# Routing with its statistics inside and a reordered entry; linear attention with banks by kind

**Trace summary.** The page is one execution under the profiler, slowest core; times in us unless marked ns, Lnnn a source line. Parts: engine busy times, 40 slices in busy tenths (PEclk is TensorE's granted clock), DMA queues, the critical chain, the costliest instruction groups (busy, mean ns, idle before and its releaser), DMA issues. The chain is left out here.

```text
span 3471.6 us, 48615 instructions
## 1 busy us (share of the span) xinstructions
PE 2820.5 (81%) x16340; PEld 2057.5 (59%) x16340; DVE 1773.3 (51%) x2690; ACT 1730.4 (50%) x3845; POOL 1597.2 (46%) x1408
## 2 busy tenths in 40 slices
PE   4888888888864599999956887778778537999998
PEld 2444444444433488888835555555555426888887
DVE  6999999999973111111026666666666620111110
ACT  4888888888746211111126556655766561111111
POOL 4888988988854311111106535543554261111111
PEclk8999999999996799999977988788889758999999
DMA  4672222222225421221024134323522272131110
GB/s 146 174 183 92 74 68 74 71 69 69 74 75 201 174 72 69 93 100 69 15 83 124 73 111 135 110 77 110 147 85 90 73 250 103 70 123 70 70 71 15
DMA packets 162074, 343.12 MB, mean 99 GB/s; under 512 B 16712, under 2 KB 110347, under 8 KB 153633
## 3 DMA queue, kind: packets, MB, share of 16 engines
q1 hardware_dynamic: 142656, 289.09, 26.1%
q0 software_dynamic: 17920, 50.50, 4.3%
q10 hardware_dynamic: 1248, 0.31, 0.0%
HBM read 228.92 MB, written 115.12 MB: 99 GB/s over the span
## 5 line engine op out<-in xcount | busy, mean ns | idle before, releaser
L660 POOL TENSOR_TENSOR ssm_hh<-ssm_hh,ssm_crep 128x1024 f32<-128x1024 f32 x256 | 605.3, 2367 | 123.8 <-DVE ssm_hh L821 119.3
L821 DVE TENSOR_TENSOR_SCAN ssm_hh<-ssm_Ad,ssm_slot 128x1024 f32<-128x1024 f32 x256 | 584.3, 2283 | 20.6 <-DVE ssm_slot L815 0.5
L398 PE MATMUL ssm_yps<-ssm_hh,ssm_diag 128*128 128x512 f32 x1024 | 503.6, 597 | 12.4 <-POOL ssm_hh L660 12.3
L534 ACT ACTIVATE ssm_vT<-ssm_xn,ssm_BT 128x256 f32<-128x256 f32 x960 | 407.6, 495 | 0.0
L388 PEld LDWEIGHTS ssm_slot<-g_ident,ssm_vT 128*128 128x128 f32 x2048 | 231.1, 142 | 292.6 <-DVE ssm_hh L821 152.5
L388 PE MATMUL ssm_slot<-g_ident,ssm_vT 128*128 128x128 f32 x2048 | 298.8, 280 | 90.7 <-DVE ssm_hh L821 58.7
L524 ACT ACTIVATE ssm_Ad<-ssm_delta,ssm_negA 128x1024 f32<-128x1024 f32 x256 | 293.9, 1148 | 136.5 <-DVE ssm_hh L821 128.3
L1899 POOL TENSOR_TENSOR gla_Fr<-gla_Fr,gla_later 128x512 f32<-128x512 f32 x256 | 323.7, 1295 | 76.4 <-DMA gla_Fr<-gla_frow 76.4
L1171 ACT ACTIVATE f1e_h<-f1e_psH 128x512 f32<-128x512 f32 x160 | 95.6, 597 | 492.7 <-PE f1e_psH L1139 492.7
L1171 ACT ACTIVATE f2e_h<-f2e_psH 128x512 f32<-128x512 f32 x160 | 95.6, 597 | 491.8 <-PE f2e_psH L1139 491.8
L815 DVE SCALAR_TENSOR_TENSOR ssm_slot<-ssm_Ad,ssm_slot 128x1024 f32<-128x1024 f32 x256 | 309.7, 1210 | 25.3 <-PE ssm_slot L388 21.1
(11 more groups left out here) (326 smaller groups left out, 4487.8 us busy)
## 6 DMA issues: line engine op xcount, KB each, us to landing
ssm_crep<-ssm_crows SPq DMA_DIRECT2D x128, 512.0 KB, 3.7
gla_Fr<-gla_frow SPq DMA_DIRECT2D x64, 1024.0 KB, 4.7
slots<-g_zero SPq DMA_DIRECT2D x54, 771.0 KB, 7.7
f1e_rows<-slots SPq DMA_DIRECT2D x40, 514.0 KB, 10.2
f2e_rows<-slots SPq DMA_DIRECT2D x40, 514.0 KB, 10.2
f1w<-in_W SPq DMA_DIRECT2D x16, 1024.0 KB, 7.8
f2w<-in_W SPq DMA_DIRECT2D x16, 1024.0 KB, 7.9
g_xres<-in_x SPq DMA_DIRECT2D x8, 1024.0 KB, 11.8
```

The source lines that it names most:

```text
L398: last = nc.tensor.matmul(yps[:, c, h * HALF:(h + 1) * HALF], diag[:, k, :], hh[t % RING][:, h * HALF:(h + 1) * HALF], start=(n == 0), sto ...
L534: ins = a.activation(vT[N % 2][:, q, :], xn[b % 2][:, q, :], ACT.Copy, scale=BT[b % 2][:, q % 2, q // 2, n:n + 1])
L660: p_.tensor_tensor(hh[t % RING][:, :], hh[t % RING][:, :], crep[N % 3][:, :], ALU.mult).then_inc(s_hc, 1)
L821: v.tensor_tensor_scan(hh[t % RING][:, :], Ad[t % 3][:, :], slot[t % 2][:, :], 0.0, ALU.mult, ALU.add).then_inc(s_h, 1)
```

**Starting point.**

| what | us |
|---|---|
| median of 3 runs (lowest to highest) | 3468.12 (3465.16 to 3470.78) |
| the profiled execution's own time, its span | 3473.43, 3471.6 |
| PE / DVE / ACT / POOL busy in the whole span | 2820.5 / 1773.3 / 1730.4 / 1597.2 |
| window 1790 to 2735, the linear attention: PE / DVE / ACT / POOL busy | 741.07 / 600.76 / 585.12 / 470.32 |
| granted TensorE clock in that window | 0.86 |
| one sequence of it, from one set of norm roots on ScalarE to the next | 2033.34 to 2152.49 |
| in that sequence: first decay tile starts, the last tiles end | 2072.75, about 2143.8 |
| window 2746 to 2773, first group of the second routing: PE / DVE / ACT / POOL busy | 14.68 / 17.50 / 12.87 / 0.00 |
| window 2773 to 2801, second group: DMA share, GB/s | 0.69, 226 |

**Reference program.**

```python
x = x + ssm(_layernorm(x))
x = x + ffn(_layernorm(x))
x = x + gla(_layernorm(x))
x = x + ffn(_layernorm(x))

def ffn(x):                      # 8 experts, cap = 1.25 * tokens / 8
    t = x.reshape(-1, D)
    probs = softmax(t @ Wr); idx = argmax(probs); pmax = max(probs)
    onehot = one_hot(idx, E)
    pos = sum(cumsum(onehot, 0) * onehot, -1) - 1      # place in the expert's queue
    kept = pos < cap
    h = relu(einsum('ecd,edf->ecf', rows of each expert, W1))
    eout = einsum('ecf,efd->ecd', h, W2)
    return where(kept, eout[slot], t) * where(kept, pmax, 1)

def gla(x):                      # 16 heads of 16 features
    q, k, v = silu(x @ Wq.T), silu(x @ Wk.T), silu(x @ Wv.T)
    f = log_sigmoid(x @ Wf.T); k = k / norm(k)
    S = exp(f[t]) * S + outer(k[t], v[t]); o[t] = q[t] @ S      # over the tokens
    o = o * sigmoid(x @ Wg1.T @ Wg2.T)
    return layernorm(o) * ln_w @ Wo.T
```

**Modification.** The norm statistics of a routed layer move into the routing program, where VectorE computes them ahead of the first norms; SyncE issues the layer's loads there, and the barrier of a program without counters that need a start value is left out. ScalarE waits for the residual's factors only ahead of the residual. The third group's norms are split around the second group's arithmetic, and the fourth group's norms come ahead of the third group's arithmetic.

In the linear attention each kind of chunk product has a bank: scores 0 to 3, turned q and k 4, the inner product and its turning back 5, state products 6, the next sequence's preparation 7. VectorE's products signal the bank's counter themselves. Preparation pieces move on TensorE ahead of the previous chunk's products, one `turn_x` per chunk; the turning back goes ahead of the state product `U`, on VectorE too. The next sequence's first four norms come at the end of its predecessor's projections.

```diff
-        self.nc.all_engine_barrier()
+        if self.ordinary:
+            self.nc.all_engine_barrier()
...
-def norm_stats(nc, g, tag):
...
+                for out, src in k.loads:
+                    sp.dma_start(out, src).then_inc(s_k, 16)
+                for q in range(2):
+                    load_expert(sp, dram, w1[q], w2[q], s_w[q], q)
...
+                a.preload_act_table_set("natural_log_exp_and_others")
+                a.wait_ge(s_ve, 1)
+                a.activation(y0[:, :], ve[:, :], ACT.Ln).then_inc(s_ln, 1)
+                a.wait_ge(s_ln, 1)
+                a.activation(y0[:, :], y0[:, :], ACT.Exp, scale=-0.5).then_inc(s_y0, 1)
                 a.wait_ge(s_k, k.loaded)
-                a.wait_ge(s_one, 2)
...
                     copy_x(n, 1)
+                    a.wait_ge(s_one, 2)
                     a.wait_ge(s_xn, (n + 1) * U)
...
-                def norm(n):
-                    for h in (2 * n, 2 * n + 1):
-                        if h >= RING:
-                            v.wait_ge(*scattered(h - RING))
+                def stats():
+                    st, mean, rstd = g.st, g.mean, g.rstd
+                    dm, yy = r1, mb
+                    v.tensor_tensor(dm[:, :], st[:, :, 1], st[:, :, 4], ALU.subtract).then_inc(s_rs, 1)
...
+                    v.scalar_tensor_tensor(ve[:, :], ve[:, :], 1.0 / D, dm[:, :], ALU.mult, ALU.add).then_inc(s_ve, 1)
+                    v.memset(tot[:, :, :], 0.0).then_inc(s_rs, 1)
+                    v.wait_ge(s_y0, 1)
...
+                def norm(n, ts=range(4)):
                     for j in range(4):
-                        for t in range(4):
+                        for t in ts:
                             i = n * U + j + 4 * t
+                            h = 2 * n + t // 2
+                            if h >= RING and j == 0 and t % 2 == 0:
+                                v.wait_ge(*scattered(h - RING))
...
+                stats()
                 norm(0)
...
-                for n in range(NG):
-                    group(n)
-                    if n + 2 < NG:
-                        norm(n + 2)
+                group(0)
+                norm(2, (0, 1))
+                group(1)
+                norm(2, (2, 3))
+                norm(3)
+                group(2)
+                group(3)
...
-        for out, src in k.loads:
-            nc.sync.dma_start(out, src).then_inc(s_k, 16)
-        for q in range(2):
-            load_expert(nc.sync, dram, w1[q], w2[q], s_w[q], q)
-        norm_stats(nc, g, tag + "n_")
-        route(nc, g, dram, tag + "r_", slots, dst, s_fill, k, s_k)
...
+    def released(self, it, name):
+
+        q, before = self.use(it, name)
+        return self.free[q], before + 2
...
-        pieces = {1: prepared[0:2], 2: prepared[2:4], 3: prepared[4:6], 4: prepared[6:7], 6: prepared[7:9]}
-
-        def chunk_plan(pieces):
+        wide = range(8)
+        early = {0: ["x0"], 1: ["x1"], 2: ["x2"], 3: ["x3"], 4: ["g1"], 5: ["zf"], 6: ["FT0"]}
+        late = {2: ["g0"], 6: ["FT1"]}
+
+        def chunk_plan(early, late):
             plan = []
             for c in range(C):
                 if c + 1 < C:
-                    plan += [f"T{c + 1}"]
-                plan += [f"S{c}{r}" for r in range(HG)]
+                    plan += [(f"T{c + 1}", 4)]
+                plan += [(f"S{c}{r}", r) for r in range(HG)]
+                plan += [(n, 7) for n in early.get(c, [])]
                 if c:
-                    plan += [f"t{c - 1}", f"i{c - 1}"]
+                    plan += [(f"t{c - 1}", 5), (f"i{c - 1}", 6)]
+                if c:
+                    plan += [(f"o{c - 1}", 5)]
                 if c + 1 < C:
-                    plan += [f"U{c}"]
-                plan += pieces.get(c, [])
-                if c:
-                    plan += [f"o{c - 1}"]
-            return plan + [f"t{C - 1}", f"i{C - 1}", f"o{C - 1}"]
-
-        banks = Banks(m, prepared + project0, chunk_plan(pieces) + project1, chunk_plan({}) + sum(output, []), B - 1)
+                    plan += [(f"U{c}", 6)]
+                plan += [(n, 7) for n in late.get(c, [])]
+            return plan + [(f"t{C - 1}", 5), (f"i{C - 1}", 6), (f"o{C - 1}", 5)]
+
+        banks = Banks(m, by_turn(prepared + project0 + tail, wide), chunk_plan(early, late) + by_turn(project1 + tail, wide),
+                      chunk_plan({}, {}) + by_turn(sum(output, []), wide), B - 1)
...
-                        pe.wait_ge(e_A.sem, e_A.after(b, c * G + G - 1))
+                        for r in range(HG):
+                            pe.wait_ge(*banks.released(key, f"S{c}{r}"))
...
+                        if key is not Banks.LAST:
+                            if c < 4:
+                                turn_x(b + 1, key, c)
+                            elif c == 4:
+                                narrow(b + 1, key, 1)
+                            elif c == 5:
+                                turn_z(b + 1, key)
+                            elif c == 6:
+                                sum_f(b + 1, key, 0)
                         if c:
                             intra(c - 1)
                             inter(c - 1)
+                        if c:
+                            turn_back(c - 1)
                         if c + 1 < C:
                             pe.wait_ge(*banks.emptied(key, f"U{c}"))
                             bank = banks.of(key, f"U{c}")
@@ -1662,18 +1664,10 @@
                                                         v2[:, c * D + q * P:c * D + (q + 1) * P], start=True, stop=True)
                             last.then_inc(banks.full_sem(key, f"U{c}"), 1)
                         if key is not Banks.LAST:
-                            if c in (1, 2):
-                                turn_x(b + 1, key, 2 * c - 2)
-                                turn_x(b + 1, key, 2 * c - 1)
-                            elif c == 3:
+                            if c == 2:
                                 narrow(b + 1, key, 0)
-                                narrow(b + 1, key, 1)
-                            elif c == 4:
-                                turn_z(b + 1, key)
                             elif c == 6:
-                                sum_f(b + 1, key)
-                        if c:
-                            turn_back(c - 1)
...
                             last.then_inc(e_D.sem, 1)
+                        if key is not Banks.LAST:
+                            if c == 3:
+                                narrowed(b + 1, key, 0)
+                            elif c == 7:
+                                summed_f(b + 1, key, 1)
                         if c:
                             copy_intra(c - 1)
                         if c + 1 < C:
                             copies(b, key, c + 1)
                         if key is not Banks.LAST:
-                            if c in (1, 2):
-                                turned_x(b + 1, key, 2 * c - 2)
-                                turned_x(b + 1, key, 2 * c - 1)
-                            elif c == 3:
-                                narrowed(b + 1, key, 0)
+                            if c < 4:
+                                turned_x(b + 1, key, c)
+                            elif c == 4:
                                 narrowed(b + 1, key, 1)
-                            elif c == 4:
+                            elif c == 5:
                                 log_sigmoid(b + 1, key)
                             elif c == 6:
-                                summed_f(b + 1, key)
+                                summed_f(b + 1, key, 0)
...
+                    if more:
+                        inverse_root(b + 1)
+                        norm_x(b + 1, key, range(4))
...
                         v.tensor_tensor(o1[c % 2], hv(banks.of(key, f"i{c}")[:, 0:D]), eF[:, c * H:(c + 1) * H].unsqueeze(2).broadcast_to([P, H, HD]),
-                                        ALU.mult).then_inc(t8.sem, 1)
-                        v.wait_ge(t8.sem, t8.count() + 1)
-                        v.sem_inc(banks.free_sem(key, f"i{c}"), 1)
...
+                        v.wait_ge(*banks.released(key, f"i{c}"))
                         turned, t1 = banks.of(key, f"o{c}"), o1[c % 2]
-                        v.tensor_tensor(t1, t1, turned[:, :].rearrange("p (h k) -> p h k", k=HP)[:, :, 0:HD], ALU.add).then_inc(t8.sem, 1)
-                        v.wait_ge(t8.sem, t8.count() + 1)
-                        v.sem_inc(banks.free_sem(key, f"o{c}"), 1)
+                        v.tensor_tensor(t1, t1, turned[:, :].rearrange("p (h k) -> p h k", k=HP)[:, :, 0:HD], ALU.add).then_inc(banks.free_sem(key, f"o{c}"), 1)
+                        v.wait_ge(*banks.released(key, f"o{c}"))
...
-                                            ALU.mult).then_inc(e_A.sem, 1)
-                            v.wait_ge(e_A.sem, e_A.after(b, n))
-                            v.sem_inc(banks.free_sem(key, f"S{c}{r}"), 1)
```

(129 more changed lines are left out.)

4 lines of the change are left out of this document (2 added, 2 removed).

**Outcome.** The kernel now needs 2.4% less time.

The changed kernel takes 3382.59 us (median of 4 runs, 3381.75 to 3384.99) against 3466.64 us for the kernel before in the same comparison: a ratio of 0.9761, interval 0.9743 to 0.9778, that is 84 us less. The profiled spans are 3381.6 and 3471.6 us, 90 us apart, with almost the same work in them.

What follows compares the result with a forecast made beforehand. The prediction took ScalarE as the busiest chain in the attention's chunk stage and looked for the waits that end last. It summed 70 us (attention) + 30 us (routing) = 100 us, so 3468 - 100 = 3368 us, range 3330 to 3412 us.

Steps and rivals of the forecast that it cites:

- ScalarE's 90.1 us of waits for preparation pieces: Linear attention's chunk stage: ScalarE stands still preparing the next sequence; about 7/8, 79 us, can go, 70 us counted.
- a bank of its own, with the early issue: Linear attention: an own bank for preparation, issued ahead of the previous chunk's products, should remove most of ScalarE's waits.
- the attention's 70 us: Linear attention: gain counted from ScalarE's shorter waits for the next sequence's preparation, 70 of 100 us in all.
- the single bank for turned q and k: Linear attention: this one bank was expected to return some of the removed waiting; no size of its own.
- the routing's 30 us: Two routed layers: 17 us gained in each, 34 us, with perhaps 4 us taken by more simultaneous transfers.
- 4 us for more simultaneous transfers: Routed layers: more transfers at the same time were expected to take back perhaps 4 us.
- The start: Start of each routed layer: 7 us from statistics, loads and barriers off the path, 4 us from ScalarE's earlier first copies.
- The 8.11 us: Routing: read as VectorE's wait for the statistics, part of the basis for counting 7 us.
- The first idle gap of GpSimd: Routing: GpSimd's scatter idles 7.65 us while norms wait for ring space; this gap should close, 6 us.
- The feared stall: Attention, strongest way to slower: TensorE stalls on shared banks, 2 us over 64 chunks, 128 us, 3496 us; slower: 0.03.

**Why the prediction came near, and where it was wrong.**

**The main cause.** Nearly half of the 84 us is the routing: with the changed routing alone the kernel took 3423.66 us, 38.8 us less than the kernel before beside it (1.2%). In the trace its first scatter comes 13.3 us sooner, as the statistics, the loads and a barrier no longer stand ahead of the norms and ScalarE's copies no longer behind the residual's factors; splitting the third group's norms lets the second group scatter 4.3 us sooner (second layer). The other half is the attention, and there the early place of the next sequence's preparation on TensorE, ahead of the previous chunk's products: with banks dealt in turn, putting these pieces back behind the state product raised the time from 3357.96 to 3453.78 us, and ScalarE's waits for them came to 123.8 us.

**Right: which waits end.** The prediction took 79 us of ScalarE's 90.1 us of waits for preparation pieces to be removable and counted 70 us. After the change the trace lists 3.3, 2.1 and 0.8 us of them, and the chunk stages of seven sequences take 429.2 and not 496.3 us.

**Wrong: what ends them.** The prediction held that a bank of its own, with the early issue, does it. The bank is not needed: with the early order and banks in turn the kernel took 3357.96 us, 25 us less than with banks by kind. A piece issued straight after the scores is not behind products that wait for ScalarE, and the bank that it gets in turn has been read long before: before the change TensorE waited 82.5 us ahead of these pieces for banks that ScalarE gives back, and with the early order and banks in turn not at all. Whether own banks help pieces at the old place was not run.

**Wrong in size: the attention's 70 us.** The chunk stages alone lost 67.1 us, but the attention only 49.4 us. The step that failed is that a gain on ScalarE's chunk stage was passed to the end of the kernel unpriced: over seven sequences the stretch from the last decay tile to the norm roots grew from 60.8 to 85.2 us. Most of this is the mask of the next sequence on GpSimd: it starts when that sequence's decay sums are in DRAM and back, and now falls on the short steps with which VectorE makes the finished sequence's moments. With the mask held back these stretches took 62.8 us, and the kernel 3372.87 us. The shared banks delay the last products too: the second half of the decay sums waits for the copy of the first and goes ahead of the last scores, for which VectorE waits 3.59 us in one sequence. Issued behind the scores, these sums left stretches of 56.8 us; but that moved the mask as well, into the projections, which grew by 33.5 us, and the kernel took 3391.41 us. So how much of the longer ends the shared banks make by themselves is not separated. The prediction had named the single bank for turned q and k as a place where time returns, without a price of its own, and had not seen the mask at all.

**Mis-sized: the routing's 30 us.** It was 34 us less 4 us for more simultaneous transfers, and measured 19.3 + 20.9 = 40.2 us in the trace. The start was taken at 11 us a layer, 7 for the statistics and 4 for ScalarE's copies, and gave 13.3 us, 7.8 until the norms begin and 5.4 behind. (The 8.11 us read as a wait for the statistics were VectorE's idle time ahead of them.) The first idle gap of GpSimd between two groups' scatters was to give 6 us and gave 4.3 us, because the scores of the second group were late: VectorE waited 15.60 us for them. Later gaps and the way to the experts gave 3.4 us that were not counted. No row had shown the 4 us for transfers, and no such loss showed: from the last group's first scatter to the experts' first load the second layer took 28.4 us, 28.8 before.

**Luck in the sum.** 100 us were predicted and 84 us measured (89.6 us by the stages of the traces). The routing gave 10 us more than counted and the attention 21 us less, so the two misses cancel in part, and the total came nearer than its terms.

**The feared stall** of TensorE on shared banks, priced at 2 us in every chunk and 128 us in all, exists and is far smaller. TensorE waits 26.5 us, in 30 waits, for the bank of turned q and k (12.7 us in 7 waits before) and 13.5 us, in 16 waits, for the preparation bank. VectorE feels it in its wait for scores: 62.1 us in 20 waits, 12.7 us before and 10.0 us with banks in turn. Twelve of the 20 waits, 2.6 to 5.9 us each and 50.8 us together, are in the fourth and the eighth chunk of six sequences, whose scores follow a piece issued late on the preparation bank.

**Open.** The 25 us between banks by kind and in turn are 15.3 us less in the chunk stages and 34.3 us less in the ends, against 25.0 us more in the projections. The granted clock of TensorE in one chunk stage was 0.79 before (2072 to 2144 us), 0.84 after (2040 to 2101 us) and 0.93 with banks in turn (2034 to 2093 us); what of the gain is the clock and what the waits was not separated. The parts of the routing were not run one by one.

**What to carry to other kernels.**

On an engine that works in order, ask first what stands ahead of a piece of side work, and only then which buffer it has: having it ahead of products that wait for another engine was worth 96 us here with buffers in turn, while buffers by kind cost 25 us with the same order. Follow a gain to the end of its loop: an engine that finishes sooner meets the next stage's work at another moment, and a mask that had stretched mainly one VectorE step, by about 1 us, fell on a chain of short steps and stretched three.

**What the runs showed of the hardware.**

A short VectorE step beside a running GpSimd pass can take about as long as one of the pass's instructions. On 8 elements per partition a step took 0.17 us alone. Beside the mask, whose four instructions took 4.92 us in all, four steps in a row took 1.18 to 1.20 us each, so a chain of four waited four times. Not every step waits: between two such steps one `tensor_tensor` took 0.15 us in the changed kernel. The Trainium skill, "SBUF — State Buffer", section "Who interferes with whom", says that VectorE and GpSimd share a port pair which whoever issues first holds for the whole instruction, and that VectorE needs it in its two-port modes (`tensor_scalar` can enter them) or with two SBUF inputs beside a GpSimd instruction that reads SBUF. The trace agrees for `tensor_scalar` (1.13 and 1.12 us), for `scalar_tensor_tensor` with two inputs (1.18 us) and, but for that one step, for `tensor_tensor` (1.18 to 1.20 us). With the decay sums issued later the mask moved from three of these steps to four others, and the kernel took 3391.41 and not 3382.59 us although the stretches from the last decay tile to the norm roots had become 28.4 us shorter.
